# Output contractions turned to tokens on the partitions in a two-branch transformer layer with adaptive normalization

### What does this kernel compute?

```python
mod = (_silu(L0_c) @ L0_wmod).reshape(L0_c.shape[0], 6, 1, -1)
sa, ca, ga, sb, cb, gb = (mod[:, 0], mod[:, 1], mod[:, 2], mod[:, 3], mod[:, 4], mod[:, 5])
ga = (2 * (ga >= 0) - 1) * jnp.maximum(jnp.abs(ga), 0.25)
gb = (2 * (gb >= 0) - 1) * jnp.maximum(jnp.abs(gb), 0.25)
h = _layernorm(x, axis=-1) * (1 + ca) + sa
x = x + ga * _L0_attn_ref(h, L0_attn_w_qkv, L0_attn_w_swiglu, L0_attn_w_out)
h = _layernorm(x, axis=-1) * (1 + cb) + sb
x = x + gb * _L0_ffn_ref(h, L0_ffn_w_gate, L0_ffn_w_up, L0_ffn_w_down)

# _L0_attn_ref(x, w_qkv, w_swiglu, w_out):
q, k, v = jnp.split(_rms(x) @ w_qkv.T, 3, axis=-1)
w = jnp.exp(_rms(k))
y = jax.nn.sigmoid(_rms(q)) * (jnp.cumsum(w * v, axis=1) / (jnp.cumsum(w, axis=1) + 1e-06))
u, g = jnp.split(y @ w_swiglu.T, 2, axis=-1)         # 2 * 1024 wide
return x + u * jax.nn.silu(g) @ w_out.T
# _L0_ffn_ref: (silu(x @ w_gate.T) * (x @ w_up.T)) @ w_down.T, 1024 wide
```

### Which lines change?

The output contractions O and Dn take the 128 tokens of an activation tile as the stationary operand and 256 columns of the output weights as the moving one, so their results have tokens on the partitions. x1 and the output are kept that way, and the transposes X are gone, as are the transposed load of x and the transposed output. A gate now multiplies along the row, so it is needed as a row broadcast to all partitions: the gates of all entries are computed as rows, written to memory, and three broadcast loads per entry bring them back (ga twice, gb once). VectorE applies a gate in place in PSUM and adds in a second instruction. `base` is made by GpSimd from h and a plain copy of x in two instructions. The order of the first steps is changed: weight chunk 5 is split by VectorE and no longer by GpSimd, v of entry 0 is scaled and multiplied in one instruction, and several pieces of work stand elsewhere.

```diff
+        def h_home(b):
+
+            if isinstance(b, int) and b < 2:
+                return base[:, 1, :, :] if b else h2_sb[:, :, :]
+            return h_sb[:, :, :]
+
+        def on_tiles(row):
+            return row[:, :].unsqueeze(1).to_broadcast([P, TPB, D])
...
+            def load_xb(B):
+
+                sp.dma_start(base[:, B[2], :, :], x_bat[B[0]]).then_inc(xb_loaded[B[2]], 16)
+
+            def gate_row(b, part):
+                src = rows_dram[2, b:b + 1, :] if isinstance(b, int) else rows_dram[2, bass.ds(b, 1), :]
+                return src[:, part * D:(part + 1) * D].partition_broadcast(P)
+
+            def load_ga_base(b):
+                sp.dma_start(ga_base[:, :].unsqueeze(1), gate_row(b, 0)).then_inc(gab_loaded, 16)
+
+            def load_ga_x1(b):
+                sp.dma_start(ga_x1[:, :].unsqueeze(1), gate_row(b, 0)).then_inc(gax_loaded, 16)
+
+            def load_gb(b):
+                sp.dma_start(gb_out[:, :].unsqueeze(1), gate_row(b, 1)).then_inc(gb_loaded, 16)
...
+            def step(B, more=3):
+
                 b = B[0]
-                if x:
+                if more > 2:
                     load_x(nxt(B, 3))
+                if more > 1:
+                    sp.wait_ge(base_done, b + 2)
+                    load_ga_base(b + 2)
                 sp.wait_ge(h2_done, TPB * b)
                 load_rows2(b)
-                if r1:
+                if more > 2:
                     sp.wait_ge(h_done, TPB * (b + 3))
                     load_rows1(b + 3)
-                if not first:
-                    store(nxt(B, -2))
-                if xT:
-                    sp.wait_ge(x1_ready, KD * (b + 1))
-                    load_xT(nxt(B, 2))
+                store(nxt(B, -2))
+                load_gb(b - 1)
+                if more:
+                    sp.wait_ge(x1_ready, b + 1)
+                    load_ga_x1(b + 1)
+                if more > 1:
+                    load_xb(nxt(B, 2))
 
...
+            def base_part(B):
+
+                b, half, p = B
+                o, h = base[:, p, :, :], h_home(b)
+                x = o
+                pool.wait_ge(gab_loaded, 16 * (b + 1))
+                pool.wait_ge(hT_ps, b + 1)
+                pool.wait_ge(hsq_ready, TPB * (b + 1))
+                if isinstance(b, int) and b == 1:
+                    x = x_sb[:, p, :, :]
+                else:
+                    pool.wait_ge(xb_loaded[p], 16 * (half + 1 - p))
+                pool.tensor_tensor(h, h, on_tiles(ga_base), ALU.mult).then_inc(gh_done, 1)
+                pool.wait_ge(gh_done, b + 1)
+                pool.tensor_tensor(o, h, x, ALU.add).then_inc(base_done, 1)
+
...
             def step(B, attn=True, more=True):
                 b = B[0]
+                if attn:
+                    base_part(nxt(B))
                 low(s_step(b, 0), 0)
...
-            def base_part(B):
-                b = B[0]
-                ve.wait_ge(xT_loaded[B[2]], 16 * (B[1] + 1))
-                ps = hT_home(b)[0]
-                for f in range(KD):
-                    o = base[:, B[2], f, :]
-                    last = ve.scalar_tensor_tensor(out=o, in0=by_feat(ps)[:, f, :], scalar=gate_of(gates, f, b),
-                                                   in1=o, op0=ALU.mult, op1=ALU.add)
-                last.then_inc(base_done, 1)
...
             def x1_part(B, acc):
                 b, half, p = B
                 ve.wait_ge(o_done, b + 1)
+                ve.wait_ge(gax_loaded, 16 * (b + 1))
+                ve.scalar_tensor_tensor(out=by_tile(acc), in0=by_tile(acc), scalar=1.0 / 8, in1=on_tiles(ga_x1),
+                                        op0=ALU.mult, op1=ALU.mult).then_inc(go_done, 1)
                 if isinstance(b, int) and b < 2:
-                    ve.wait_ge(base_done, 2)
                     ve.wait_ge(rows_stored[1], 16)
                 else:
                     ve.wait_ge(out_stored[p], 16 * half)
-                for f in range(KD):
-                    ve.scalar_tensor_tensor(out=x1T[:, p, f, :], in0=by_feat(acc)[:, f, :],
-                                            scalar=gate_of(gates_s, f, b), in1=base[:, p, f, :],
-                                            op0=ALU.mult, op1=ALU.add).then_inc(x1_ready, 1)
-
-            def ln2_stats(b):
-                ve.wait_ge(x1_ps, b + 1)
-                for t in range(TPB):
-                    ve.bn_stats(bn2[:, t, :], by_tile(mps[1])[:, t, :]).then_inc(bn2_done, 1)
+                ve.wait_ge(base_done, b + 1)
+                ve.wait_ge(go_done, b + 1)
+                ve.tensor_tensor(x1[:, p, :, :], by_tile(acc), base[:, p, :, :], ALU.add).then_inc(x1_ready, 1)
+
+            def ln2_stats(B):
+                b, _, p = B
+                ve.wait_ge(x1_ready, b + 1)
+                for t in range(TPB):
+                    ve.bn_stats(bn2[:, t, :], x1[:, p, t, :]).then_inc(bn2_done, 1)
                 ve.wait_ge(bn2_done, TPB * (b + 1))
                 ve.sem_inc(stats_seen, 1)
...
             def out_part(B):
                 b, _, p = B
                 ve.wait_ge(d_done, b + 1)
-                for f in range(KD):
-                    o = x1T[:, p, f, :]
-                    ve.scalar_tensor_tensor(out=o, in0=by_feat(acc_d)[:, f, :], scalar=gate_of(gates_s, KD + f, b),
-                                            in1=o, op0=ALU.mult, op1=ALU.add).then_inc(out_ready, 1)
+                ve.wait_ge(gb_loaded, 16 * (b + 1))
+                ve.scalar_tensor_tensor(out=by_tile(acc_d), in0=by_tile(acc_d), scalar=0.5, in1=on_tiles(gb_out),
+                                        op0=ALU.mult, op1=ALU.mult).then_inc(gd_done, 1)
+                ve.wait_ge(gd_done, b + 1)
+                o = x1[:, p, :, :]
+                ve.tensor_tensor(o, by_tile(acc_d), o, ALU.add).then_inc(out_ready, 1)
 
...
+            def gate_sign():
+
                 ve.wait_ge(gate_step, 1)
+                ve.tensor_scalar(gate_sgn, gate_raw, 0.0, 0.5, ALU.is_ge, ALU.subtract).then_inc(gate_step, 1)
+
+            def gate_abs():
+                ve.wait_ge(gate_step, 2)
+                ve.scalar_tensor_tensor(out=gate_raw, in0=gate_raw, scalar=-1.0, in1=gate_raw,
+                                        op0=ALU.mult, op1=ALU.max).then_inc(gate_step, 1)
+
+            def gate_rows():
                 ve.wait_ge(gate_step, 3)
+                ve.wait_ge(rows_stored[0], 16)
+                ve.scalar_tensor_tensor(out=rows_sb[2], in0=gate_raw, scalar=0.5, in1=gate_sgn,
+                                        op0=ALU.max, op1=ALU.mult).then_inc(gate_step, 1)
 
...
-            for f, acc in enumerate((acc_d, acc_o)):
-                ve.wait_ge(d_half, f + 1)
-                o = x1T[:, b % 2, f, :]
-                ve.scalar_tensor_tensor(out=o, in0=acc[:, half(0)], scalar=gate_of(gates_s, KD + f, b), in1=o,
-                                        op0=ALU.mult, op1=ALU.add).then_inc(out_half, 1)
+            ve.wait_ge(gb_loaded, 16 * NBATCH)
+            for t, acc in enumerate((acc_d, acc_o)):
+                ve.wait_ge(d_half, t + 1)
+                o = x1[:, b % 2, t, :]
+                ve.scalar_tensor_tensor(out=acc[:, half(0)], in0=acc[:, half(0)], scalar=0.5, in1=gb_out[:, :],
+                                        op0=ALU.mult, op1=ALU.mult).then_inc(gd_half, 1)
+                ve.wait_ge(gd_half, t + 1)
+                ve.tensor_tensor(o, acc[:, half(0)], o, ALU.add).then_inc(out_half, 1)
...
-                for f in range(KD):
-                    out = acc[:, f * SEQ:(f + 1) * SEQ]
+                for t in range(TPB):
+                    out = acc[:, t * D:(t + 1) * D]
                     for k in range(2):
-                        c = out_col(w0, 2 * s + k, f)
-                        hi, lo = a_hi[:, s, k * SEQ:(k + 1) * SEQ], a_lo[:, s, k * SEQ:(k + 1) * SEQ]
-                        first = s == 0 and k == 0 and f == 0
+                        c, a = out_col(w0, 2 * s + k), k * SEQ + t * P
+                        hi, lo = a_hi[:, s, a:a + P], a_lo[:, s, a:a + P]
+                        first = s == 0 and k == 0 and t == 0
                         end = s == STEPS - 1 and k == 1
-                        pe.matmul(out, w_hi[:, c:c + P], hi, start=first, stop=False, skip_group_check=True)
-                        pe.matmul(out, w_hi[:, c:c + P], lo, start=False, stop=False, skip_group_check=True)
-                        last = pe.matmul(out, w_lo[:, c:c + P], hi, start=False, stop=end, skip_group_check=True)
+                        pe.matmul(out, hi, w_hi[:, c:c + D], start=first, stop=False, skip_group_check=True)
+                        pe.matmul(out, hi, w_lo[:, c:c + D], start=False, stop=False, skip_group_check=True)
+                        last = pe.matmul(out, lo, w_hi[:, c:c + D], start=False, stop=end, skip_group_check=True)
                 if s == STEPS - 1:
                     last.then_inc(done, 1)
...
             def O(b, s):
                 first = isinstance(b, int) and b == 0
```

(130 more changed lines are left out.)

177 lines of the change are left out of this document (79 added, 98 removed).

### What did one profiled run look like?

One profiled execution on the slowest core, in us unless ns is written; L12 is line 12 of the kernel. 1 busy time (PEld: TensorE's weight loads), 2 busy tenths in 40 slices (PEclk: granted clock), 3 DMA queues, 4 the chain that ended last, 5 costly groups with the idle time before them and its releaser, 6 DMA issues.

```text
span 673.0 us, 14560 instructions
## 1 busy us (share of the span) xinstructions
PE 660.6 (98%) x5335; PEld 641.3 (95%) x5335; DVE 494.1 (73%) x946; ACT 300.0 (45%) x679; POOL 264.7 (39%) x227
## 2 busy tenths in 40 slices
PE   8989999999999999999999999999999999999998
PEld 6778989999999999999999999999999999999997
DVE  6788887768686777877677686777868677575363
ACT  6755645353443535344353443534444353533222
POOL 5675563333333343333433343233333334233322
PEclk9899999999999999999999999999999999999999
DMA  8533011010101100010111001111010000000000
GB/s 317 171 112 111 17 44 37 32 48 25 39 16 31 47 31 31 16 47 31 31 47 31 31 16 39 39 31 47 18 43 17 16 31 16 17 17 17 17 17 17
DMA packets 15929, 29.52 MB, mean 44 GB/s; under 512 B 1920, under 2 KB 2176, under 8 KB 15904
## 3 DMA queue, kind: packets, MB, share of 16 engines
q1 hardware_dynamic: 15904, 29.19, 13.0%
HBM read 24.92 MB, written 4.26 MB: 43 GB/s over the span
## 4 chain that ended last, share of the span: by engine, by line
PE 85%; DVE 8%; ACT 2%; issue 2%; POOL 1%; DMA 1%; SPq 0%; DVEq 0%; POOLq 0%; ACTq 0%
PE bank L1258 16%; PE bank L1259 16%; PE bank L1260 16%; PE bank L1283 8%; PE bank L1285 8%; PE bank L1284 8%; PE bank L1359 3%; PE bank L1357 3%; PE bank L1358 3%; PE bank L1337 3%; DVE act L856 1%; DVE act L860 1%; PE bank L1390 1%; POOL a_lo L431 1%; DVE den L1002 1%
## 5 line engine op out<-in xcount | busy, mean ns | idle before, releaser
L431 POOL TENSOR_TENSOR a_lo<-act,a_hi 128x512 fp32r<-128x512 f32 x127 | 171.2, 1348 | 339.7 <-ACT a_hi L577 339.7
L577 ACT ACTIVATE a_hi<-act 128x512 fp32r<-128x512 f32 x127 | 80.2, 631 | 181.4 <-DVE act L860 181.4
L1258 PE MATMUL bank<-h2T_hi,w_hi 128*128 128x256 f32 x512 | 145.4, 284 | 0.0
L1258 PE MATMUL bank<-yT_hi,w_hi 128*128 128x256 f32 x512 | 143.3, 280 | 0.1
L1259 PE MATMUL bank<-h2T_lo,w_hi 128*128 128x256 f32 x512 | 142.9, 279 | 0.0
L1260 PE MATMUL bank<-h2T_hi,w_lo 128*128 128x256 f32 x512 | 142.9, 279 | 0.0
L1259 PE MATMUL bank<-yT_lo,w_hi 128*128 128x256 f32 x512 | 142.9, 279 | 0.0
L1260 PE MATMUL bank<-yT_hi,w_lo 128*128 128x256 f32 x512 | 142.9, 279 | 0.0
L856 DVE SCALAR_TENSOR_TENSOR act<-act,bank 128x512 f32<-128x512 f32 x127 | 86.1, 678 | 74.6 <-ACT act L572 73.7
L1283 PE MATMUL bank<-a_hi,w_hi 128*128 128x256 f32 x496 | 139.8, 282 | 0.7 <-POOL a_lo L431 0.7
L1285 PE MATMUL bank<-a_hi,w_lo 128*128 128x256 f32 x496 | 138.5, 279 | 0.0
(11 more groups left out here) (132 smaller groups left out, 1051.7 us busy)
## 6 DMA issues: line engine op xcount, KB each, us to landing
rows<-mod_rows SPq DMA_DIRECT2D x30, 256.0 KB, 3.1
stage<-weights SPq DMA_DIRECT2D x27, 256.0 KB, 4.5
x_sb<-x SPq DMA_DIRECT2D x16, 256.0 KB, 2.9
base<-xT SPq DMA_DIRECT2D x16, 256.0 KB, 2.7
outT<-x1T SPq DMA_DIRECT2D x15, 256.0 KB, 2.0
x1T<-wmod SPq DMA_DIRECT2D x2, 512.0 KB, 3.8
act<-wmod SPq DMA_DIRECT2D x1, 512.0 KB, 6.6
outT<-x1T SPq DMA_DIRECT2D x2, 128.0 KB, 1.7
```

The lines of the kernel that those rows point to most:

```text
L431: pool.tensor_tensor(a_lo[:, s, :], act[:, s % NACT, :], a_hi[:, s, :].bitcast(F32), ALU.subtract).then_inc(alo_ready, 1)
L577: se.activation(a_hi[:, s, :], act[:, s % NACT, :], ACT.Copy).then_inc(ahi_ready, 1)
L1258: pe.matmul(out, w_hi[:, c:c + P], hi, start=k == 0, stop=False)
```

### How fast was the old version?

| what | before |
|---|---|
| time, median of 3 | 675.01 us |
| time of the profiled execution | 674.86 us |
| its span | 673.0 us |
| TensorE (PE) busy | 660.6 us, 98%, 5335 matmuls |
| TensorE weight loads (PEld) busy | 641.3 us, 95% |
| VectorE (DVE) busy | 494.1 us, 73% |
| ScalarE (ACT) busy | 300.0 us, 45% |
| GpSimd (POOL) busy | 264.7 us, 39% |
| chain that ended last | PE 85%, DVE 8%, ACT 2%, issue 2% |

### Did it help?

New time over old: 1.0061, so slower.

| | before | after |
|---|---|---|
| time, median of 6 runs each | 675.63 us (673.89 to 676.29) | 679.45 us (678.87 to 680.04) |
| ratio | | 1.0061, 95% interval 1.0049 to 1.0073 |
| span of the profiled execution | 673.0 us | 677.5 us |
| cumulative sum of entry 3 starts | 110.91 us | 117.26 us |
| twelve steps from there, each | 40.07 us | 39.85 us |

What follows compares the result with a forecast made beforehand. TensorE was taken to bound the kernel, busy 408.00 of 408.00 us in the repeated stretch. 675.0 - 7.0 + 0.6 = 668.6 us, with the start at zero net; fewer waits made it 668.3 us, range 665.0 to 671.7.

Steps and rivals of the forecast that it cites:

- the transposes are worth 0.44 us an entry: Repeated batches, TensorE: removing four x1 transposes gives back about 0.44 us per batch, 7.0 us over 16 batches.
- since waits also go: Whole kernel: disappearing waits lower the summed 668.6 us to a forecast of 668.3 us.
- The turned contractions keep their shape, so they should keep the slot: TensorE contractions: same number of matmuls and 128x128 by 256 shape, so the same matmul slot, 0.12 us.
- Work put on GpSimd is free; it has room: Repeated stretch: GpSimd, busy 145.58 of 408 us, takes two passes of about 1.35 us per batch free if nothing is late.
- zero net, give or take 3 us: First 120 us: VectorE work removed against first x1 waiting for gate rows and base; net zero, give or take 3 us.
- The change removes base and the column gates from VectorE: From 20 to 40 us, VectorE busy 16.99 of 20 us: the change takes this work off it; no separate size.
- VectorE loses base but applies each gate in two passes, about the same in sum: Each batch, VectorE: gate passes over 512 elements, about 0.69 us each, replace base at about the same total.
- six new passes of GpSimd all land on the chain: First three batches: six 1.35 us passes delay first x1 and layer norms, plus 8.1 us, near 676.7; chance of slower 0.04.
- TensorE idles 2.1 us: From 20 to 40 us: TensorE idles 2.1 us, within the uncertain first 120 us.
- The new second pass at the very end costs 0.6 us: Last half tile: a second pass of 0.48 us plus a gap of about 0.1, all exposed, plus 0.6 us.

### Why was the prediction wrong?

The forecast was 668.3 us (665.0 to 671.7); the kernel took 679.45. The kernel became slower because its first 117 us became 6.35 us longer, and the largest part of that is base on GpSimd: with GpSimd's two passes left out for the first three entries the kernel took 675.29 us, and TensorE stood 4.0 us earlier at the cumulative sum of entry 3. What the change won on TensorE was too little to pay for it, as the turned contraction gave half of it back.

- **"TensorE bounds the kernel; the transposes are worth 0.44 us an entry, 7.0 us in all."** Right. The kernel before with only the transposes left out ran at 39.61 us a step and not 40.07, and took 668.99 us, a ratio of 0.9897. The further 0.3 us that were taken off the sum "since waits also go" are not borne out: that kernel gained 0.55 us up to entry 3, less than the two groups of transposes taken out there are worth.
- **"The turned contractions keep their shape, so they should keep the slot."** Wrong. With the operands put back in their old places, and nothing else, the step fell from 39.85 to 39.61 us and the kernel took 675.97 us. These 0.25 us a step are more than half of what the transposes gave. Of them 0.14 lie in the 96 contraction matmuls, 1.5 ns each and too little to see in one row, and 0.08 in three groups of expansions that the change doesn't touch. With another activation tile as the moving operand the step stayed at 39.90 us, so it isn't the weights as the moving operand that cost; the step is long with activations stationary. Why stays open.
- **"Work put on GpSimd is free; it has room."** Right from 202 to 610 us, where TensorE was busy without a gap with GpSimd at 175.49 us of 408. Wrong in the start, which the prediction put at "zero net, give or take 3 us". The wait that it named there was small: the first x1 waited 0.17 us for base and not at all for its gate row. Room was read from a busy share, 14.56 of 20 us, but what counts is who stands behind the new work in the queue. A GpSimd scale of four numbers per partition (`rqk`) began 3.3 us after its input was there. Base of entry 2 ended just as the input came, and had pushed the low parts of two weight chunks and another small scale in between. The exponential, the weighted v and the cumulative sum of entry 2 all waited: the sum began at 81.42 us and not at 75.90. Without the passes it began at 77.72.
- **"The change removes base and the column gates from VectorE" from 20 to 40 us.** Wrong in the sign. The column gates had cost 1.2 us there; the rows cost 4.0 us, most of it in two passes of 1.78 and 1.77 us over 16 partitions. VectorE was busy 17.53 us and not 16.99. It was 1.94 us ahead of the kernel before when it made the low part for the cumulative sum of entry 1 (34.33 against 36.27 us), and 0.71 us behind when it came to y of that entry (46.35 against 45.64 us).
- **"VectorE loses base but applies each gate in two passes, about the same in sum."** Too low by about 1 us an entry, at no cost where TensorE is full: from 202 to 610 us VectorE was busy 315.17 us and not 304.53. The gate passes are as the prediction has them, about 0.7 us each; 0.7 us an entry is the longer `var`, the addition of a constant to LayerNorm 2's two variances.
- **The rival, "six new passes of GpSimd all land on the chain", was priced too high but named the right thing.** It put 8.1 us on the chain, for 676.7 us. About 4 us were exposed, and the path was another: not the first x1 but the small scales in GpSimd's queue. That its 676.7 us came nearer to the 679.45 is luck, as it had neither the turned matmuls nor the gate rows in it.
- **"TensorE idles 2.1 us" from 20 to 40 us, so the start has slack to use.** TensorE's own work is worth next to nothing there: the contraction turned back moved entry 3 by 0.09 us. Its waits grew instead, and its clock fell. From 60 to 100 us it was busy 32.76 us and not 36.23, with waits of 2.4, 2.2 and 2.6 us. The mean granted clock, 1.00 before, was 0.91 from 60 to 80 us and 0.93 from 80 to 100: a stretch at 1.2 GHz came behind the wait of 2.4 and one behind that of 2.6 us. The kernel before had one such stretch, from 20 to 40 us (0.91, and 1.00 now).
- **"The new second pass at the very end costs 0.6 us."** About right. The last two instructions of VectorE after are

```profile
674.44 0.42 DVE L1312 SCALAR_TENSOR_TENSOR bank<-bank,gb_out 128x256 f32<-128x256 f32 x1
674.90 0.42 DVE L1315 TENSOR_TENSOR x<-bank,x 128x256 f32<-128x256 f32 x1
```

and take 0.88 us from start to end, where one of 0.48 us stood: 0.4 us more. The whole end, from the last cumulative sum on, became 0.72 us longer.

The sum in ratios: the transposes -1.03%, the turned matmuls +0.63% (1.0061 against 0.9998), the first six passes of base +0.66% (1.0061 against 0.9995). That makes +0.26%, and +0.61% was measured. What is left, about 0.35% or 2.4 us, is no larger than the uncertainty of the sum, as each term has one of 0.1 to 0.3%. The traces show it more sharply: with the first six passes of base left out TensorE came to entry 3 at 113.29 us, and the kernel before without its transposes at 110.36. So 2.9 us of the start belong neither to base nor to the transposes. The order of step 1 is not their cause: with the old order put back on TensorE, ScalarE and VectorE the kernel took 682.09 us, a ratio of 1.0092 and not 1.0061. Taking away the 2.6 us wait for a weight chunk gave nothing either: with that part of GpSimd's queue in another order and y of entry 2 made ready for its product one place earlier, the kernel took 680.70 us, and TensorE waited 2.6 us for y instead. The gate rows and the two-pass gates of VectorE are candidates, and neither was left out alone.

A second effect of GpSimd in the start is that it slows VectorE. LayerNorm 2 read x1 in PSUM before, and its first pass took 474 ns on average; it reads x1 in SBUF now and takes 555 ns, and beside base of entry 1 two of them took 2.30 us where two had taken 0.87. Base is not alone in that: with base left out there, the same two took 2.96 us beside GpSimd's splits. The kernel before had the effect too: its next two passes of that LayerNorm, with both inputs in SBUF, took 2.52 us beside a split. All four together took 3.39 us before, 4.50 with the change and 3.84 with base left out. The Trainium skill says in SBUF — State Buffer, "Who interferes with whom", that a VectorE instruction with two inputs in SBUF contends with a GpSimd instruction that reads SBUF, while one with at most one such input doesn't, outside VectorE's two-port modes. This case agrees: the 127 passes with one operand in PSUM that gate the activations took 0.63 to 0.69 us throughout, and making y, which has both inputs in SBUF, took 1.63 us and not 0.69 once a weight split ran beside it.

### What carries over to other kernels?

Where one engine is full in the steady stretch, price a change there by start-to-start times, and try each changed operand place alone: 0.25 us a step, 1.5 ns a matmul in the turned contractions and some in the expansions, ate half of what four removed transposes gave. Price the start separately, by its own chain, and move work onto an engine's queue only after asking which small results stand behind it. And before removing one wait in a start that four engines share, find out which chain ends next: here a wait of 2.6 us went and another of 2.6 us came.

### What did the runs show of the hardware that was not expected?

- Which operand is stationary matters at the same shape: a step with 96 matmuls of 128x128 by 256 was 39.85 us with activations stationary, 39.61 us with weights stationary, and 39.90 us with activations in both places.
- With one input moved from PSUM to SBUF, a VectorE pass that never took more than 480 ns took up to 1519 ns beside GpSimd's work, and 555 ns on average; its median stayed at 474 ns.
- An addition of two numbers per partition (`var`) went from 169 to 1023 ns in the median though its operands didn't move. In the repeated steps it now starts 0.3 us into a low part of GpSimd's and ends with it (335.99 and 335.96 us in one step), where it started after one before. No run tried this alone.
- A wait for several results can be put down to one that had long been there: the 2.6 us put down to ScalarE's high part of a weight chunk, done since 87.6 us, ended at 96.92 us when GpSimd was through with the low part of the same chunk.
